# Layernorm, sparse MLP and base weight on eight cores: the first four tiles by halves of the contraction, and other orders of bisections, weight sums, first and last loads

## What was changed

Tiles 0 to 3 are normalized and transposed for quarters 0 and 2 ahead of unit 0 (all that an even base unit's contraction reads), and for quarters 1 and 3 inside unit 0; the logits and the activation sums are cut alike. Tiles 0 and 1 are read from `OB`, tiles 2 and 3 from parts of `XA`, and all four quadrants of the first base weight are loaded without a wait. Tile 4 moves to base units 1 and 2, tile 5 to unit 3, tile 6 stays in 5 and tile 7 in 7; their loads move too. In base units the sum S3 comes after the eviction of product 4. The 8 bisections go to slots 21, 23, 24, 26, 27, 29, 30, 32, VectorE counting three columns of eight and ScalarE five (four each before). The counts start at slot 34. At the start of the down projection the last quadrant's load goes ahead of one activation block, three activation blocks come behind later waits, and the first unit's S3 is made later. The last result is stored by SyncE in four parts.

```diff
-GAP_BIS = 21
-GAP_COUNT = 30
+GAPS_BIS = (21, 23, 24, 26, 27, 29, 30, 32)
+GAP_COUNT = 34
+NBD = 3
...
-        out.append(max(ready, out[-1] + (5 if g < 9 else 4)) if out else GAP_COUNT)
+        out.append(max(ready, out[-1] + (5 if g < 8 else 4)) if out else GAP_COUNT)
...
-        XB = [WBF[:, 4096:8192], WBF[:, 8192:12288], OF[:, 6144:10240], OF[:, 2048:6144]] + [OF[:, 6144:10240]] * 4
+        XB = [OF[:, 2048:6144], OF[:, 6144:10240], None, None] + [OF[:, 6144:10240]] * 4
+        XBA = {t: [XA[:, APOS[m], :, 256:512].bitcast(F32) for m in ms] for t, ms in ((2, (3, 7)), (3, (6, 4)))}
...
+        def turn(t, q):
+            return 4 * t + q if t >= 4 else 8 * (q % 2) + 2 * t + q // 2
...  (SyncE)
-            load_wb(0, B10)
-            load_wb(0, B00)
-            e.wait_ge(s_xn, 4)
-            load_wb(0, B11)
-            e.wait_ge(s_xn, 8)
-            load_wb(0, B01)
-            x_tile(4)
+            for s in (B10, B00, B11, B01):
+                load_wb(0, s)
             for w in range(NVW - 1):
                 load_next_wb(w)
-                if w in (1, 3, 5):
-                    x_tile(5 + w // 2)
+                if w in (0, 2, 3, 5):
+                    x_tile({0: 4, 2: 5, 3: 6, 5: 7}[w])
...
-            e.wait_ge(s_pr, 7 * (NU - 1) + D_FREE[1])
-            load_a(0, 1)
             e.wait_ge(s_pr, 7 * (NU - 1) + 7)
             e.wait_ge(s_sb, 2 * NU)
             load_ob(0, B01)
+            for i in range(2):
+                e.wait_ge(s_pst[i], 16 * ((NCP + 1 - i) // 2))
+            load_a(0, 1)
+            e.wait_ge(s_yl[1], 32)
             load_a(0, 7)
             load_a(0, 6)
...
+            for j in range(NJ):
+                r, c = 512 * (j // 2) + 256 + 128 * (j % 2), 1024 * (NOP - 1) + 512
+                e.wait_ge(s_do11, 4 * (NV - 1) + j + 1)
+                e.dma_start(out=yd[r:r + 128, c:c + 512], in_=YR[s % 3][:, j, :]).then_inc(s_yt, 16)
...  (TensorE)
             def w_unit(w):
-                tile = 4 + w // 2 if w < NVW and w % 2 else None
+                tile = {2: 4, 3: 5, 5: 6, 7: 7}.get(w)
+                first = 0 if w == 2 else 2
                 for p in range(7):
                     w_product(w, p)
-                    if tile is not None and 2 <= p < 6:
-                        x_transposes(tile, p - 2)
+                    if w == 0 and 1 <= p < 5:
+                        x_transposes(p - 1, 1)
+                        x_transposes(p - 1, 3)
+                    if tile is not None and first <= p < first + 4:
+                        x_transposes(tile, p - first)
...
             for t in range(4):
-                for q in range(4):
-                    x_transposes(t, q)
-                logits(t)
+                x_transposes(t, 0)
+                x_transposes(t, 2)
+                logits(t, (0, 2))
...  (ScalarE; w_unit)
+                elif w == 0:
+                    quarters(0)
...
+                    if w == 0 and p < 4:
+                        quarters(p)
+                        x_out(p - 1, 1)
+                        if p == 3:
+                            x_out(3, 1)
+                    elif w == 2 and p < 4:
+                        x_out(4, p)
...
             for t in range(4):
                 rstd(t)
                 normalize(t, 0)
-                normalize(t, 1)
+                normalize(t, 2)
                 x_out(t, 0)
-                normalize(t, 2)
-                x_out(t, 1)
-                normalize(t, 3)
...  (VectorE; w_unit)
                 e.wait_ge(s_wl[b][slot[B11]], n[B11])
-                e.wait_ge(s_wl[b][slot[B01]], n[B01])
-                e.tensor_tensor(out=wslot(w, "S3"), ...).then_inc(s_ws3, 1)
                 e.tensor_tensor(out=wslot(w, B10), ...).then_inc(s_ws7, 1)
                 if kb:
                     for j in range(2):
                         e.wait_ge(s_wp, 14 * w + j + 1)
                         e.tensor_tensor(out=EW[j], in0=wbank(w, 0, j), in1=EW[j], op=ALU.add).then_inc(s_wd4, 1)
+                    if w == 1:
+                        half_sums(1, (2,), (1,))
+                        half_sums(1, (1,), (1,))
                     e.drain()
                 else:
                     e.wait_ge(s_wa4, 2 * pair + 2)
+                e.wait_ge(s_wl[b][slot[B01]], n[B01])
+                e.tensor_tensor(out=wslot(w, "S3"), ...).then_inc(s_ws3, 1)
                 for j in range(2): ...                      # s_w5
                 e.tensor_tensor(out=wslot(w, B11), ...).then_inc(s_ws1, 1)
                 e.tensor_tensor(out=wslot(w, B01), ...).then_inc(s_ws6, 1)
+                if w == 1:
+                    half_sums(1, (7, 6))
...  (VectorE; out_unit)
                 e.wait_ge(s_ol[slot[B11]], n[B11])
-                e.wait_ge(s_ol[slot[B01]], n[B01])
+                if v:
+                    e.wait_ge(s_ol[slot[B01]], n[B01])
...
+                if v == 0:
+                    e.wait_ge(s_ol[slot[B01]], n[B01])
+                    e.tensor_tensor(out=oslot(v, "S3"), ...).then_inc(s_s3, 1)
...  (VectorE; unit 0)
+            def w_first():
+                half_sums(0, (5, 2, 1), (1,))
+                ...                                         # s_ws7, s_ws3, s_w5
+                x_out(0, 3)
+                ...                                         # s_ws1, s_ws6
+                x_out(1, 3)
+                half_sums(0, (7, 6))
+                x_out(2, 3)
+                ...                                         # s_w1
+                x_out(3, 3)
+                half_sums(1, (5, 2, 1), (0,))
+                w_s4(1)
+                half_sums(1, (5,), (1,))
             for t in range(4):
                 stats(t)
                 variance(t)
                 if t:
-                    x_out(t - 1)
-            x_sums(0, (5, 2, 1))
-            x_out(3)
-            e.wait_ge(s_xn, 8)
+                    x_out(t - 1, 2)
+                if t == 2:
+                    half_sums(0, (5, 2, 1), (0,))
             w_s4(0)
-            x_sums(1, (5, 2, 1))
-            for w in range(NVW):
+            x_out(3, 2)
+            w_first()
+            for w in range(1, NVW):
                 w_unit(w)
```

More of the change, by code:

```diff
@@ L39 @@
 QUAD = {B00: (0, 0), B01: (0, 1), B10: (1, 0), B11: (1, 1)}
+XS_ORDER = [(5, 0), (2, 0), (1, 0), (5, 1), (2, 1), (1, 1), (7, 0), (7, 1), (6, 0), (6, 1)]
+XS_AT = {mj: i + 1 for i, mj in enumerate(XS_ORDER)}
 NOP = 4
@@ L60 @@
 NG = len(GROUPS)
-NBIS = 8
 NSAMP = 1024
@@ L302, in _, with x_half @@
         def _(e):
-            def x_tile(t):
[L304 to L308, removed]
+            def x_half(t, h):
+                r = tile_row(t)
+                src = xd[r:r + 128, 2048 * h:2048 * h + 2048]
+                if t in XBA:
+                    src = src.rearrange("p (k c) -> p k c", c=128)
+                e.dma_start(out=x_part(t, h, 2), in_=src).then_inc(s_x[4 + 2 * t + h], 16)
+            def x_tile(t):
+                if t >= 4:
+                    e.wait_ge(s_xn, 12 if t == 4 else 4 * t)
                 for h in range(2):
-                    e.dma_start(out=XB[t][:, 2048 * h:2048 * h + 2048], in_=xd[r:r + 128, 2048 * h:2048 * h + 2048]
-                                ).then_inc(s_x[4 + 2 * t + h], 16)
+                    x_half(t, h)
             def load_b(i, s):
@@ L580, in _ @@
                 y_load(s)
-            for s in range(4 * NV):
+            for s in range(4 * NV - 1):
                 y_store(s)
@@ L596, in x_transposes, with logits @@
                 mm.then_inc(s_xtr, 1)
-            def logits(t):
-                for q in range(4):
-                    evicted(e, 4 * t + q)
+            def logits(t, qs):
+                for q in qs:
+                    evicted(e, turn(t, q))
                 tt, j = t % 2, t // 2
[L603 to L609, removed]
+                jj = 4 * tt + j
+                for q in qs:
+                    for k in range(8):
+                        hc = 8 * q + k
+                        m = ((3, 7), (6, 4))[tt][hc // 16]
+                        mm = e.matmul(bank(7)[:, 36 * jj:36 * jj + 36],
+                                      XA[:, APOS[m], hc % 16, 128 * j:128 * j + 128], A36[:, hc, :],
+                                      start=(t == 0 and hc == 0), stop=(hc == 31), skip_group_check=True)
                 mm.then_inc(s_lgt, 1)
@@ L694, in w_product @@
                 for j in range(2):
+                    if w < 2 and (m, j) in XS_AT:
+                        e.wait_ge(s_xs, 10 * w + XS_AT[m, j])
                     if m == 4:
@@ L726, in w_unit @@
             def w_unit(w):
-                tile = 4 + w // 2 if w < NVW and w % 2 else None
+                tile = {2: 4, 3: 5, 5: 6, 7: 7}.get(w)
+                first = 0 if w == 2 else 2
                 for p in range(7):
                     w_product(w, p)
-                    if tile is not None and 2 <= p < 6:
-                        x_transposes(tile, p - 2)
+                    if w == 0 and 1 <= p < 5:
```

(77 more changed lines are left out.)

82 lines of the change are left out of this document (52 added, 30 removed).

## The computation

```python
xn = _layernorm(x)
s = silu(einsum('bsh,ih->bsi', xn, w_gate))            # h 4096, i 11008
_, idx = top_k(-abs(s), k=i // 2); s[idx] = 0          # per token
s = s * einsum('bsh,ih->bsi', xn, w_up)
mlp = einsum('bsi,hi->bsh', s, w_down)
base = einsum('bsi,oi->bso', xn, W) + b                # 4096 x 4096
gates = softmax(einsum('bsi,ei->bse', xn, Wr))         # 4 experts, rank 8
lora = einsum('bse,bseo->bso', gates * 2.0, lora_out)  # xn through A and Bm
return x + mlp + base + lora
```

## Where the time went without the edit

| | us |
|---|---|
| median of 3 runs (3640.9 to 3666.57) | 3642.57 |
| profiled execution, its own time | 3640.05 |
| span of its slowest core (all: 3623.3 to 3638.1) | 3638.1 |
| TensorE (PE) busy, 16832 instructions | 3562.2 (98%) |
| VectorE (DVE) busy | 2491.9 (68%) |
| ScalarE (ACT) busy | 894.4 (25%) |
| granted clock of the eight cores, mean share of full speed | 0.994 to 0.998 |

### One profiled run, no edit

How to read it: one execution, slowest core, us unless ns; L and a number is a source line. 1 busy time by engine, 2 the same in 40 slices (tenths; PEclk the granted TensorE clock), 3 DMA queues, 4 the chain that set the end, 5 groups by cost and what they waited for, 6 DMA issues and landing times.

```text
span 3638.1 us, 47122 instructions; the slowest of 8 cores (3623.3 to 3638.1 us)
## 1 busy us (share of the span) xinstructions
PE 3562.2 (98%) x16832; PEld 1622.8 (45%) x16832; DVE 2491.9 (68%) x3077; ACT 894.4 (25%) x1483; POOL 310.8 (9%) x439
## 2 busy tenths in 40 slices
PE   5999999999999999999999999999999999999999
PEld 3444434444444444444444444444444444444444
DVE  6784587667666679876777667766566666656665
ACT  5441156656655553200000000000000000000000
POOL 0000000000000000000100000000121111111111
PEclk8999999999999999999999999999999999999999
DMA  6763858555645457648964444444977867867864
GB/s 223 239 216 118 162 120 165 139 134 128 142 136 127 127 161 229 197 148 176 187 172 148 143 151 145 151 141 133 314 244 240 287 209 251 284 212 266 274 217 145
DMA packets 235556, 673.20 MB, mean 185 GB/s; under 512 B 108880, under 2 KB 108880, under 8 KB 211520
## 3 DMA queue, kind: packets, MB, share of 16 engines
q1 hardware_dynamic: 168736, 417.52, 39.0%
q0 software_dynamic: 66592, 252.67, 23.5%
HBM read 501.68 MB, written 162.66 MB: 183 GB/s over the span
## 4 chain that ended last, share of the span: by engine, by line
PE 92%; DMA 2%; DVE 1%; DVEq 1%; ACT 1%; issue 1%; SPq 1%; ACTq 0%; POOLq 0%; POOL 0%
PE PSA L628 54%; PE PSA L767 28%; PE PSA L713 9%; DMA BIG<-wo 2%; DVEq L1364 1%; SPq L375 1%; DMA BIG<-wgu 1%; PE PSA L595 0%; ACT OB L878 0%; PE PSA L771 0%; DVE OB L1105 0%; DMA BIG<-x 0%; PE PSA L607 0%; ACT OB L894 0%; ACT BIG L833 0%
## 5 line engine op out<-in xcount | busy, mean ns | idle before, releaser
L628 PE MATMUL PSA<-BIG 128*128 128x512 bf16 x9632 | 2083.0, 379 | 9.2 <-ACT OB L913 6.7
L628 PEld LDWEIGHTS PSA<-BIG 128*128 128x128 bf16 x9632 | 942.6, 98 | 1148.6 <-issue 15.5
L767 PE MATMUL PSA<-BIG 128*128 128x512 bf16 x4816 | 1051.7, 379 | 5.0 <-DVE OB L1462 5.0
L767 PEld LDWEIGHTS PSA<-BIG 128*128 128x128 bf16 x4816 | 471.5, 98 | 574.7 <-issue 7.6
L894 ACT ACTIVATE OB<-OB,SC 128x1024 bf16<-128x1024 bf16 (+1 forms) x352 | 397.4, 1129 | 167.0 <-DVE OB L1093 141.3
L713 PE MATMUL PSA<-BIG 128*128 128x512 bf16 x1792 | 397.7, 382 | 19.3 <-DVE OB L1363 13.7
L713 PEld LDWEIGHTS PSA<-BIG 128*128 128x128 bf16 x1792 | 174.2, 98 | 233.3 <-issue 33.6
L1316 DVE TENSOR_TENSOR OB<-PSA,OB 128x512 f32<-128x512 f32 x86 | 59.4, 691 | 256.8 <-PE PSA L628 219.0
L1171 DVE TENSOR_SCALAR_CACHE_REDUCE OB<-OB,SC 128x1024 bf16<-128x1024 bf16 (+1 forms) x176 | 220.9, 1255 | 20.4 <-issue 4.9
L952 ACT ACTIVATE OB<-PSA 128x512 f32<-128x512 f32 x64 | 38.1, 597 | 691.0 <-PE PSA L767 679.5
L921 ACT ACTIVATE OB<-PSA 128x512 f32<-128x512 f32 x86 | 50.6, 588 | 572.5 <-PE PSA L628 572.5
(11 more groups left out here) (156 smaller groups left out, 2405.0 us busy)
## 6 DMA issues: line engine op xcount, KB each, us to landing
BIG<-wgu SPq DMA_DIRECT2D x344, 512.0 KB, 4.0
BIG<-wo SPq DMA_DIRECT2D x48, 1408.0 KB, 8.4
BIG<-wo SPq DMA_DIRECT2D x64, 1024.0 KB, 6.6
yp<-OB POOLq DMA_DIRECT2D x128, 512.0 KB, 7.8
OB<-yp POOLq DMA_DIRECT2D x128, 512.0 KB, 6.6
pd<-OB POOLq DMA_DIRECT2D x43, 896.0 KB, 6.2
BIG<-pd SPq DMA_DIRECT2D x21, 1408.0 KB, 14.8
st<-OB POOLq DMA_DIRECT2D x43, 512.0 KB, 4.0
```

The source lines that it names most:

```text
L628: mm = e.matmul(gbank(i, k), src[:, 128 * kk:128 * kk + 128], XA[:, APOS[m], kk, :], start=(start and kk == 0), stop=(kk == 15), skip_grou ...
L767: mm = e.matmul(obank(v, grp, j), a[:, k, 128 * j:128 * j + 128], b[:, 512 * k:512 * k + 512], start=(start and k == 0), stop=(k == n - 1 ...
```

## Forecast, written ahead of the run

TensorE was taken to bound the kernel, busy 98% of the span, so only its gaps could be won. The terms 1 + 11 + 7 + 4.5 + 1.5 = 25 us took 3642.6 to 3618 us, range 3604 to 3634.

## Timing with the edit

Change in run time: -0.4%.

| | before | after |
|---|---|---|
| median of all runs, us | 3646.44 (14 runs) | 3633.51 (14 runs) |
| median of the undisturbed runs, us | 3644.4 (10 runs) | 3632.3 (8 runs) |
| fastest run, us | 3640.9 | 3629.19 |
| profiled execution, its own time | 3640.05 | 3633.9 |
| span of the slowest core | 3638.1 | 3632.2 |

In some executions the cores of a die show a lower granted clock and take longer; the first row holds some of these, and every other time here is of undisturbed executions. The ratio after to before is 0.996, 95% interval 0.9944 to 0.9976: 0.4% faster, some 15 us by the ratio and 12 between the medians of the undisturbed runs. The forecast was 3618 us, with a range of 3604 to 3634; the time lies at its upper end.

What follows compares the result with a forecast made beforehand.

Steps and rivals of the forecast that it cites:

- Start: Before the first base product: products start about 10 us earlier, near 43 us; moved transposes, logits and half sums leave net 1 to 2 us.
- half sums in unit 1: In base unit 1, VectorE's half sums hold back the bank it must empty there, costing about 1.5 us.
- Odd base units: Both base passes: one weight sum and the wait for the last load move behind VectorE's eviction, winning 11 of 13.7 us idle.
- Bisections: Stretch of the bisections: spread out and given 3 to 5 between the engines, they give back 7 of 8.6 us.
- Down projection: Its start: last quadrant loaded ahead of an activation block, its sum after the eviction, winning 4.5 of 5.0 us.
- strongest risk: Down projection's first unit: activation blocks land late; with VectorE stalling TensorE in units 0 and 1, costs 30 us, about 3648.
- End: After the last product: four small stores from another queue win 1.5 of 8.7 us.

## Afterwards

### Why the prediction was close, and which steps failed

The forecast was a gain of 25 us, added up from the start, the odd base units, the bisections, the start of the down projection and the end: 3618 us. Measured were some 12 to 15 us, at the upper end of the range. By stage, some 31 us were won in the start, the bisections, the second pass of the base weight and the end; 18 of them were lost again to one load that the change moved, and the down projection won nothing. The cause of the gap is mainly that load, a term that the sum left out.

Left out, and the main reason why the gain was not larger: the load of tile 5. The change issues it behind the weight loads of base unit 3 and not of unit 2, 22 us later (129.7 for 107.2 us). ScalarE's first pass over the tile stands ahead of the copies that free two banks; it sat idle for 18.75 us, and TensorE for 14.9, and came back at half clock. With this load alone put back the kernel took 3610.2 us and the first base pass was 18.1 us shorter. The diff showed the move and the order on ScalarE; the prediction treated the tiles' new places as moved work and did not ask when each transfer is issued and who stands behind its wait. Nor was it ScalarE's order in the main: with the late load kept and only the pass over the tile put behind those copies, 13.6 us of waiting came at the tile's transposes; the first base pass was 3.4 us shorter for 18.1, and the kernel took 3625.7 us for 3610.2.

Start: forecast to begin 10 us earlier and to keep 1 to 2 us after the moved transposes and half sums. Begun 9.0 us earlier on the median core. The half sums in unit 1 cost a wait of 3.2 us and not the 1.5 that I took. What the moved work cost in all can't be read alone, since the new order of the weight sums shortens the same pass: with tile 5's load early the first pass was 2.0 us longer than before, and start and pass together won 7.0 us (8.1 with that kernel's own start).

Odd base units, where an eviction by VectorE stood behind two weight sums: forecast 11 us over both passes. The mechanism is shown for the second pass: it gave 7.0 us on the median core, and with the old order of the sums alone it took 7.5 us more (cores 4 to 7). In the first pass the wait for that eviction was 4.9 to 7.0 us before, and none in the kernel with tile 5's load early; how much of it the pass got shorter by is not shown, because with the old order put back the stall for tile 5 shrank and hid it. Start and odd units together: forecast 12 to 13, won 14.0 where tile 5's load does not spoil it. The size was right as a sum; the runs do not settle the split between start and odd units.

Bisections, spread out and with three of eight columns for VectorE and five for ScalarE: forecast 7 of 8.6 us. Won 9.7 us in the gate phase; with the old bisections alone the phase was 9.1 us longer. Of TensorE's 8.6 to 9.2 us of idle time there, 1.5 to 1.6 were left. The other 2 to 3 us, which the forecast did not count, are busy time: the same 4831 instructions took 1042.4 to 1043.7 us before and 1040.4 after, and on the slowest core the window of 10 us behind the wait of 5.9 us had a clock of 0.66. Mechanism right, size low. The run put the slots, the split and the start of the counts back together, so the share of each is open.

Down projection: forecast to win 4.5 of 5.0 us. The step failed. The wait for the last quadrant is gone; it was 5.0 us on the slowest core, but such waits came to only 3.3 us on the average of the eight. A wait of 3.2 to 11.0 us, 6.6 on the average, took its place three products later: the next unit's quadrants queue behind activation blocks that SyncE may only ask for once partial outputs have landed. The stage was 4.8 us longer on the median core of that profile, and 1.0 to 2.0 us longer in three others with the same code. The prediction had named these blocks as its strongest risk, but as blocks that land late themselves; they were in time, and what stood behind them in the queue was late. With the two waits on SyncE taken out, VectorE waited for partial outputs (14.6 and 3.1 us) and no longer for the quadrants (23.3 us), TensorE still stood for 1.9 to 4.3 us, and the stage took 1056.1 to 1057.7 us, what it took before the change (1057.1). The transfers are what is scarce in this stretch: before the change they were busy 0.99 of it. A new order gave the wait to another eviction, and the two waits on SyncE left the transfers partly unused (for 10 us at a share of 0.60 on the slowest core; the same core without the waits had 0.99 there). I took the 5.0 us as a matter of order. Why the wait reached 11.0 us in one execution and only 6.8 in three others with the same code there stays open.

End: forecast 1.5 us of 8.7, won 5.5. The term was under-sized, as the traces show; no run changes the end alone. Before, GpSimd issued two stores of 512 KB over 1.42 us, once the last result was there, and they landed some 6 us later; after, three of four stores of 256 KB are on their way while the last result is made, and the kernel ends 3.25 us after the last product.

Put together on the median cores: 9.0 + 9.7 + 7.0 + 5.5 won, 2.0 in the first pass, 18.1 of tile 5 and 4.8 in the down projection lost, 6.3 us net. In the same two profiles the slowest core's span fell by 5.9 us; the medians of the undisturbed runs lie 12.1 us apart. Part of the difference is the down projection, which in the profile after was 2.8 to 3.8 us longer than in three others with the same code; the rest is not explained. With tile 5's load put back the kernel won 27.6 us over the kernel before (3637.8 to 3610.2), for 25 forecast; that the sum comes out so near is in part luck, as the 4.5 us missing in the down projection were made up by 5.5 instead of 1.5 at the end.

### What to carry to other kernels

When a diff moves a load in a queue that issues in order, write down its new time of issue and its time to land, and look up the instruction that waits for it: what that engine does next, and whose banks or buffers that frees. One load moved behind one group of others here cost 18 us, more than any single part of the change won. And where the transfers of a stretch are busy 0.99 of it, a new order of loads may only move the wait: here it put it on another eviction and won nothing, and a wait added in the queue left the transfers at a share of 0.60 for 10 us.

### What the runs showed of the hardware

- A stall costs more than its length: 14.9 us without work brought the granted clock from 1.00 to 0.50, and 48 products of 128x512 then took 13.2 us and not 10.5. The Trainium skill, "TensorE: Matmul & The Clock Gate", Part 1, gives 426.7 ns from start to start of such a product at 1.2 GHz and 215.7 at 2.4; the full-clock rows here show 34.54 us for 160 of them, 215.9 ns, and the nine begun in 3.45 us at a clock of 0.50 fit the first figure. Even the 5.9 us wait of the kernel before was followed by a window of 10 us at a clock of 0.66.
- The same code in the same stage differs by core and by execution where transfers are the limit: at the start of the down projection TensorE waited 3.2 to 11.0 us on the eight cores of one execution, and 0.6 to 6.8 in one of a kernel with the same code there. The Trainium skill, "Trainium Kernel Development and Optimization", Key Constraints, says that transfers issued from SyncE's and GpSimd's queues run on the same 16 DMA engines and interleave. The run without SyncE's two waits agrees: activation blocks asked for earlier by SyncE made GpSimd's partial outputs 14.6 us late for VectorE, for 2.2. The up phase, in which TensorE waits for nothing, took 1039.4 to 1039.5 us on every core in the profiles of the kernels before and after, and in those of five variants.
- Two transfers of 1 MB of x that were asked for at 129.7 us had landed by 142.3. From 133.4 to 148.3 us the DMA engines moved 172 GB/s, at a share of 0.51.
